# Two reorderings in a gated delta-rule kernel: ScalarE's taps among its Silus, VectorE's join behind the last sums

## The chip, the cores and the metric

One Trainium2 chip, one of its cores. The metric is the device time of one launch in microseconds, as the median of several runs. All data are float32. The engines are TensorE (PE, with its weight loads PEld), VectorE (DVE), ScalarE (ACT), GpSimd (POOL) and SyncE (SP), which only issues DMA transfers. Each engine runs its own list of instructions in the order in which it was written, and the lists are tied together by semaphores.

## The reference

The input is 2 x 512 tokens of 256 features. The layer is an attention part and a feed-forward part, each between two layer norms and added to its input. Cut to the attention part, which the change touches:

```
q, k, v, z, b, a = projections of layernorm(x)         # 16 key heads, 32 value heads of 128
q, k, v = silu(causal convolution over 4 tokens)
q, k = l2norm(q), l2norm(k);  beta = sigmoid(b);  g = -exp(A_log) * softplus(a + dt_bias)
chunks of 64 tokens:
  M = -tril(k_beta @ k.T * decay, -1);  T = inverse(I - M)
  per chunk: vn = T @ v_beta - (T @ (k_beta*exp(g))) @ state
             out = q*exp(g) @ state + (q @ k.T * decay) @ vn
             state = state*exp(g_last) + (k*decay).T @ vn
x = rmsnorm(out * silu(z)) * norm_weight;  y = x @ W_out
```

The kernel works in chunks of 128 tokens, which is the same sum in another grouping. The feed-forward part (8 experts, two chosen, and a shared one) comes after all heads.

## The kernel before, in words

After a prologue the kernel goes through the 16 key heads in `body(n, ...)`, n = 0 to 15; each holds two value heads. The name n stands for the head whose recurrence runs. In the same body the next head, h = n + 1, is prepared (v is projected and convolved, queries and keys are turned to token order, their products made), and of the head n + 2 queries and keys are projected and convolved. Each engine has its own `body` with its own order, written out by hand.

TensorE's results go to eight PSUM banks. Four (`ring_a`) serve projections, transposes, products of queries and keys and the gate z; four (`ring_b`) serve the block inverse, the recurrence and the output. A bank is used again when its last reader has counted up `drained_a` or `drained_b`; TensorE waits for that in `free_a` and `free_b`.

The path of a projection: TensorE makes it (`proj`, L645). ScalarE copies it scaled by the last weight of the convolution (`tap`, L944, into `yqk` for queries and keys or `yv` for v). VectorE adds the other three shifted products (`conv`, L1250, three instructions of 0.75 us) and so drains the bank. ScalarE then applies the Silu in place (`silu`, L950). Banks 0 to 3 of `ring_a` are used by v's four projections (jobs 4 to 7) and next by the four transposes `qk_by_token` (L665). The third of these needs v's third bank drained, the fourth needs the fourth.

The block inverse of a head: the chunk's matrix `nmat` is cut in 16 x 16 blocks. The blocks go through DRAM to one tile, are inverted on VectorE in halves (`invert_halves`, L1301 to L1308), and a block's two halves are joined by two steps of `join_halves` (L1320 to L1329): part 0 makes `corner`, part 1 the corner of the inverse and its turned copy `tblk`. SyncE waits for part 1 and carries the blocks through DRAM into `T0`, `U0` and `U1` (`blocks_back`, L325 to L334). In the next body TensorE merges blocks to 32 (`x16` L599, `u32` L602), to 64 (`x32` L605, `u64` L608) and to 128 (L624, L630), with copies by ScalarE and merges by VectorE (L1346, L1337, L1359) between them.

The recurrence of head n is `recur(n, c)` for c = 0 to 3. On VectorE each call takes a list `between` of things to do between the call's first half (L1369, L1384) and the sums of the local products (L1396). Behind the sums stand GpSimd's gate (L475), ScalarE's square (`out_square`, L1033), VectorE's `out_sum` (L1420), GpSimd's scaling (L484 to L489), and TensorE's transposes (L755) and output products (L767), which VectorE adds to `acc` (`accumulate`, L1429).

Of the kernel before, what the change touches and what calls it, by code (L numbers as in the profile page):

```python
# [115 lines left out]
def build(nc, x_in, w_qkvz, w_ba, conv_w, a_log, dt_bias, norm_w, w_out, router_w, w_gate, w_up, w_down,  # L116
# [4 lines left out]
    with ExitStack() as ctx:  # L121
# [799 lines left out]
        def _(a):  # L921
# [25 lines left out]
            def silu(h, j):  # L947

                drained_from_a(a, h, QKJ if j < 4 else VJ, j % 4)
                a.activation(silu_of(h, j), silu_of(h, j), ACT.Silu).then_inc(s["act_done"], 1)  # L950
# [91 lines left out]

            def body(n, more, most):
                h = n + 1
                if more:
                    tap(h, 4)
                    tap(h, 5)
                merge(n, "x16")
                if more:
                    tap(h, 6)  # L1050
                    tap(h, 7)
                    square(h, 0)
                    square(h, 1)
                merge(n, "x32")
                merge(n, "u64")
                if more:
                    square(h, 2)
                    square(h, 3)
                for step, g in LAST_AT:
                    merge(n, step, g)  # L1060
                recur(n, 0)
                if more:
                    silu(h, 4)
                    silu(h, 5)
                z_silu(n, 0)
                z_silu(n, 1)
                recur(n, 1)
                z_silu(n, 2)
                out_square(n, 0)
                z_silu(n, 3)  # L1070
                if more:
                    silu(h, 6)
                    silu(h, 7)
                recur(n, 2)
                if most:
                    decays(n + 2, 0)
                    tap(n + 2, 0)
                out_square(n, 1)
                if most:
                    decays(n + 2, 1)  # L1080
                out_square(n, 2)
                if most:
                    tap(n + 2, 1)
                recur(n, 3)
                out_by_channel(n, 0)
                out_by_channel(n, 1)
                out_by_channel(n, 2)
                out_square(n, 3)
                if more:
                    v_by_token(h, 0)  # L1090
                if most:
                    tap(n + 2, 2)
                    decays(n + 2, 2)
                    tap(n + 2, 3)
                    decays(n + 2, 3)
                out_by_channel(n, 3)
                if more:
                    for i in range(1, 4):
                        v_by_token(h, i)
                if most:  # L1100
                    for j in range(4):
                        silu(n + 2, j)

            tap(0, 0)
            tap(0, 1)
# [57 lines left out]
        def _(d):  # L1163
# [197 lines left out]
            def recur(n, c, between):  # L1361
                if c:

                    j = RJ["state", c]
                    filled_b(d, n, j)
                    for b in range(B):
                        u = b * CH + c
                        for r in range(R):
                            t = d.scalar_tensor_tensor(w_[:, b, r],  # L1369
                                                       ring_b[j % 4][:, (b * R + r) * D:(b * R + r + 1) * D],  # L1370
                                                       scal[:, S_NEG, u, n * R + r:n * R + r + 1], v[:, u * R + r],
                                                       ALU.mult, ALU.add)
                        if b == 0:
                            t.then_inc(s["w_done"], 1)
                        else:
                            t.then_inc(drained_b[j % 4], 1)
                if c < CH - 1:
                    for b in range(B):
                        u = b * CH + c
                        j = RJ["solve", u]  # L1380
                        if c == 0 and b == 0:
                            d.wait_ge(s["bk_done"], n + 1)
                        d.wait_ge(s["vn_done"], n * (UNITS - B) + c * B + b + 1)
                        d.tensor_tensor(vd[:, b], ring_b[j % 4][:, 0:256].rearrange("p (r d) -> p r d", r=R),  # L1384
                                        bk[:, n % 2, u].unsqueeze(2).to_broadcast([P, R, D]), ALU.mult
                                        ).then_inc(drained_b[j % 4], 1)
                for do in between:
                    do()
                for b in range(B):
                    u = b * CH + c  # L1390
                    j = RJ["local", u]
                    filled_b(d, n, j)
                    cu = core[:, u * R:(u + 1) * R].rearrange("p r d -> p (r d)")
                    if c:
                        drained_from_b(d, n, RJ["state", CH + c])
                        t = d.tensor_tensor(cu, ring_b[j % 4][:, 0:256], qs[:, b].rearrange("p r d -> p (r d)"),  # L1396
                                            ALU.add)
                    else:
                        t = d.tensor_copy(cu, ring_b[j % 4][:, 0:256])
                    t.then_inc(drained_b[j % 4], 1)  # L1400
                if c < CH - 1:
                    for b in range(B):
                        u = b * CH + c
                        j = RJ["update", u]
                        filled_b(d, n, j)
                        if c:
                            drained_from_b(d, n, RJ["update", u - 1])
                            for r in range(R):
                                t = d.scalar_tensor_tensor(st[:, b, r * D:(r + 1) * D],  # L1409
                                                           st[:, b, r * D:(r + 1) * D],  # L1410
                                                           scal[:, S_EGL, u, n * R + r:n * R + r + 1],
                                                           ring_b[j % 4][:, r * D:(r + 1) * D],
                                                           ALU.mult, ALU.add)
                        else:
                            t = d.tensor_copy(st[:, b], ring_b[j % 4][:, 0:256])
                        t.then_inc(drained_b[j % 4], 1)

            def out_sum(n, c):
                d.wait_ge(s["sq2_done"], n * CH + c + 1)
                d.tensor_reduce(ss_out[:, 2 * R * c:2 * R * c + 2 * R],  # L1420
                                sq[:, c % 2].rearrange("p (m d) -> p m d", d=D), AX.X,
                                ALU.add).then_inc(s["ss2_done"], 1)
# [64 lines left out]
            def body(n, more, most):  # L1487
                h = n + 1
                if more:
                    conv(h, 4)  # L1490
                    conv(h, 5)
                merge_u32(n)
                if more:
                    conv(h, 6)
                    conv(h, 7)
                    square_sum(h, 0)
                    square_sum(h, 1)
                merge_t64(n)
                if more:
                    square_sum(h, 2)  # L1500
                    square_sum(h, 3)
                    key_scale(h)
                    decayed(h)
                invert = [lambda: invert_halves(h, 1, 5), lambda: invert_halves(h, 5, HALF), lambda: join_halves(h, 0),
                          lambda: join_halves(h, 1)] if more else [lambda: None] * 4
                recur(n, 0, ())
                recur(n, 1, (invert[0],))
                out_sum(n, 0)
                recur(n, 2, (invert[1],))
                out_sum(n, 1)  # L1510
                recur(n, 3, [lambda: out_sum(n, 2)] + invert[2:4])
                out_sum(n, 3)
                accumulate(n, 0)
                if most:
                    conv(n + 2, 0)
                accumulate(n, 1)
                accumulate(n, 2)
                if most:
                    conv(n + 2, 1)
                    conv(n + 2, 2)  # L1520
                if most:
                    conv(n + 2, 3)
                if more:
                    accumulate(n, 3)
                else:
                    border(n)
# [169 lines left out]
```

## Time and profile before

| what | us |
|---|---|
| median of 3 runs | 1287.83 |
| the runs | 1286.95 to 1288.97 |
| the profiled execution's own time | 1291.72 |
| its span, first to last instruction | 1289.7 |
| PE busy | 1191.7 (92%) |
| VectorE busy | 934.2 (72%) |
| ScalarE busy | 721.2 (56%) |
| GpSimd busy | 407.9 (32%) |
| mean granted clock of TensorE | 0.944 |

The span is what a row's start counts from. The busy time of an engine is that of its instructions; matmuls are pipelined, so PE busy is not PE at its peak. A granted clock of 1.00 is 2.4 GHz and 0.50 is 1.2 GHz; a value between is a stretch with both. The note `[1.51 <-DVE yv L1250]` behind a row says that the engine had been idle for 1.51 us and that a VectorE instruction of L1250 which writes `yv` released it. `bank` stands for all eight banks, `U` and `T` for `U0` to `U2` and `T0`, `T1`.

### The profile page before, as it was taken

How to read it: one execution, taken by the hardware profiler on the slowest of the kernel's cores; microseconds unless marked ns; L12 is line 12 of the kernel's file. 1: busy time of each engine (PE TensorE's matmuls, PEld its weight loads, DVE VectorE, ACT ScalarE, POOL GpSimd, SP SyncE). 2: the span in 40 equal slices, each digit the busy share in tenths (PEclk: the TensorE clock that was granted, in tenths of full speed). 3: DMA queues.
4: the chain of work that ended last, by engine and by line, in shares of the span. 5: the costliest groups of instructions: out<-in, count | busy, mean ns of one | idle time of the engine just before them, and what ended most of it. 6: DMA issues, size and time to landing. Idle time of an engine off the chain costs nothing.

```text
span 1289.7 us, 26094 instructions
## 1 busy us (share of the span) xinstructions
PE 1191.7 (92%) x9720; PEld 906.3 (70%) x9720; DVE 934.2 (72%) x2169; ACT 721.2 (56%) x1658; POOL 407.9 (32%) x436
## 2 busy tenths in 40 slices
PE   6759999999999999999999999999999998969996
PEld 4338777777777686868686878777777777845553
DVE  4868777887787878787878787787878776363444
ACT  2655757575666666666666565758575755332111
POOL 3412334343424243324333233333343414140001
PEclk9889989998989898999999998999999989787998
DMA  1330211212121203030303030212112101300100
GB/s 56 94 74 18 55 37 26 66 17 70 22 68 21 72 18 74 10 83 9 84 9 83 9 74 18 63 30 49 43 38 54 21 18 21 100 1 7 43 25 33
DMA packets 173339, 55.28 MB, mean 43 GB/s; under 512 B 108352, under 2 KB 173120, under 8 KB 173216
## 3 DMA queue, kind: packets, MB, share of 16 engines
q1 hardware_dynamic: 173216, 53.62, 17.8%
q8 instruction: 80, 1.31, 0.4%
q14 instruction: 43, 0.35, 0.1%
HBM read 46.11 MB, written 7.47 MB: 42 GB/s over the span
## 4 chain that ended last, share of the span: by engine, by line
PE 67%; DVE 17%; ACT 12%; issue 2%; SPq 1%; DMA 1%; POOL 1%; POOLq 0%; DVEq 0%; ACTq 0%
PE bank L656 9%; DVE yv L1250 8%; PE bank L645 8%; PE bank L703 6%; PE bank L767 6%; PE bank L689 6%; PE bank L888 6%; PE bank L719 5%; PE bank L733 4%; PE bank L742 3%; ACT v L976 3%; ACT yqk L950 2%; PE bank L624 2%; PE bank L899 2%; PE bank L630 2%; PE bank L665 2%
## 5 line engine op out<-in xcount | busy, mean ns | idle before, releaser
L475 POOL TENSOR_TENSOR Xm<-Xm,gz 128x512 f32<-128x512 f32 x64 | 81.4, 1272 | 297.9 <-DVE Xm L1396 191.1
L1250 DVE SCALAR_TENSOR_TENSOR yv<-bank,convT,yv 128x511 f32<-128x511 f32 (+2 forms) x192 | 140.2, 744 | 43.1 <-ACT yv L944 38.6
L443 POOL TENSOR_TENSOR dec<-dec,below 128x1024 f32<-128x1024 f32 x32 | 74.8, 2361 | 267.9 <-DMA dec<-decay_rows 267.9
L1250 DVE SCALAR_TENSOR_TENSOR yqk<-bank,convT,yqk 128x511 f32<-128x511 f32 (+2 forms) x192 | 140.6, 747 | 6.5 <-ACT yqk L944 2.0
L645 PE MATMUL bank<-xnT,Wqk 128*128 128x512 f32 x256 | 123.7, 607 | 8.2 <-DVE yv L1250 8.2
L645 PE MATMUL bank<-xnT,Wv 128*128 128x512 f32 x256 | 124.4, 611 | 2.3 <-DVE nmat L1286 2.3
L767 PE MATMUL bank<-Wo,xT 128*128 128x256 f32 x512 | 123.1, 384 | 2.2 <-DVE acc L1429 1.3
L656 PE MATMUL bank<-Wz,xnT 128*128 128x256 f32 x512 | 122.5, 383 | 0.0
L767 PEld LDWEIGHTS bank<-Wo,xT 128*128 128x128 f32 x512 | 95.5, 192 | 26.5 <-issue 7.8
L656 PEld LDWEIGHTS bank<-Wz,xnT 128*128 128x128 f32 x512 | 96.0, 193 | 11.9
L1369 DVE SCALAR_TENSOR_TENSOR w_<-bank,scal,v 128x128 f32<-128x128 f32 x192 | 54.1, 345 | 67.8 <-PE bank L703 67.8
L955 ACT ACTIVATE gz<-bank 128x512 f32<-128x512 f32 x64 | 38.3, 598 | 108.1 <-PE bank L656 108.1
L703 PE MATMUL bank<-st,yqk 128*128 128x256 f32 x384 | 90.9, 380 | 2.0 <-DVE st L1409 2.0
L703 PEld LDWEIGHTS bank<-st,yqk 128*128 128x128 f32 x384 | 72.6, 190 | 18.7 <-issue 7.4
L985 ACT ACTIVATE dec<-dec,scal 128x128 f32<-128x128 f32 x256 | 81.1, 392 | 0.2
L689 PE MATMUL bank<-yqk 128*128 128x256 f32 x256 | 80.0, 469 | 0.0
L645 PEld LDWEIGHTS bank<-xnT,Wqk 128*128 128x128 f32 x256 | 47.0, 195 | 45.8 <-issue 33.7
L944 ACT ACTIVATE yv<-bank,convT 128x512 f32<-128x512 f32 x64 | 42.1, 681 | 61.0 <-PE bank L645 61.0
L489 POOL TENSOR_TENSOR Xm<-Xm,rr_out 128x512 f32<-128x512 f32 x64 | 72.9, 1139 | 5.0
L888 PE MATMUL bank<-xnT,yqk 128*128 128x512 f32 x160 | 73.2, 613 | 0.0
L665 PE MATMUL bank<-ident,yqk 128*128 128x128 f32 x256 | 47.2, 330 | 28.0 <-DVE yv L1250 22.0
L733 PEld LDWEIGHTS bank<-vn,attn 128*128 128x128 f32 x512 | 65.8, 192 | 9.8 <-issue 8.1
(195 smaller groups left out, 2498.5 us busy)
## 6 DMA issues: line engine op xcount, KB each, us to landing
dec<-decay_rows SPq DMA_DIRECT2D x32, 512.0 KB, 6.4
Wqk<-L_attn_W_qkvz_dram SPq DMA_DIRECT2D x16, 256.0 KB, 7.5
Wv<-L_attn_W_qkvz_dram SPq DMA_DIRECT2D x16, 256.0 KB, 2.8
Wz<-L_attn_W_qkvz_dram SPq DMA_DIRECT2D x16, 256.0 KB, 2.9
Wo<-L_attn_W_out_dram SPq DMA_DIRECT2D x16, 256.0 KB, 3.2
raw_blocks<-nmat SPq DMA_DIRECT2D x128, 16.0 KB, 1.7
nblk<-raw_blocks SPq DMA_DIRECT2D x16, 128.0 KB, 2.0
inv_blocks<-tblk SPq DMA_DIRECT2D x16, 128.0 KB, 1.7
```

The source lines that it names most:

```text
L443: po.tensor_tensor(rows, rows, below[:].unsqueeze(1).to_broadcast([P, M // 2, P]), ALU.add).then_inc(s["masked"], 1)
L475: po.tensor_tensor(by_chunk(core, c), by_chunk(core, c), by_chunk(gz, c), ALU.mult).then_inc(s["x_gated"], 1)
L645: mm = pe.matmul(ring_a[j % 4][:], w[:, k], xnT[:, k, b * S:(b + 1) * S], start=(k == 0), stop=(k == KT - 1))
L656: mm = pe.matmul(ring_a[c][:, b * 256:(b + 1) * 256], xnT[:, k, u * P:(u + 1) * P], Wz[:, k], start=(k == 0), stop=(k == KT - 1))
L665: mm = pe.transpose(ring_a[i][:, t * P:(t + 1) * P], yqk[:, h % 3, i, t * P:(t + 1) * P], ident[:])
L689: mm = pe.matmul(ring_a[g][:, i * 256:(i + 1) * 256].rearrange("p (x i) -> p x i", x=2), qk[:, 1], qk, start=True, stop=True)
L703: mm = pe.matmul(ring_b[j % 4][:, b * 256:(b + 1) * 256], of_unit(n, u)[:, 1 - x_], st[:, b], start=True, stop=True)
L733: mm = pe.matmul(ring_b[j % 4][:, r * D:(r + 1) * D], attn[parity][:, u * R + r], vn[:, b, r], start=True, stop=True)
L767: mm = pe.matmul(ring_b[j % 4][:, b * 256:(b + 1) * 256], xT[:, (c * B + b) * R + r], Wo[:, r], start=(r == 0), stop=(r == R - 1))
L888: mm = pe.matmul(bank[2 * b + x_][:], w[:, k], xnT[:, k, b * S:(b + 1) * S], start=(k == 0), stop=(k == KT - 1))
L985: t = a.activation(dec2[:, h % 2, m], dec2[:, h % 2, m], ACT.Exp, bias=scal[:, S_G, m // R, at:at + 1])
L1250: t = d.scalar_tensor_tensor(y_[:, back:], ring_a[j % 4][:, 0:S - back], tap_of(TAPS - 1 - back, h, j), y_[:, back:], ALU.mult, ALU.add)
```

## The change

Two places move; no instruction is added or taken away.

```diff
 # ScalarE, body(n, more, most)
                 h = n + 1
-                if more:
+                if more and n == 0:
                     tap(h, 4)
                     tap(h, 5)
                 merge(n, "x16")
...
                 if most:
-                    for j in range(4):
-                        silu(n + 2, j)
+                    silu(n + 2, 0)
+                    tap(n + 2, 4)
+                    silu(n + 2, 1)
+                    silu(n + 2, 2)
+                    tap(n + 2, 5)
+                    silu(n + 2, 3)
 # VectorE, body(n, more, most)
                 out_sum(n, 1)
-                recur(n, 3, [lambda: out_sum(n, 2)] + invert[2:4])
+                recur(n, 3, [lambda: out_sum(n, 2), invert[2]])
+                invert[3]()
                 out_sum(n, 3)
```

On ScalarE, around the border of two bodies, where `yqk` is the tile of queries and keys, `yv` that of v and `Xm` takes the x16 products, there stand before:

```order
L950 ACT_TABLE_LOAD
L950 ACTIVATE yqk<-yqk 128x512 x4
L944 ACTIVATE yv<-bank,convT 128x512 x2
L996 ACTIVATE Xm<-bank 128x4x64 x4
L944 ACTIVATE yv<-bank,convT 128x512 x2
L967 ACTIVATE sq<-bank 128x512 x2
```

and now:

```order
L950 ACT_TABLE_LOAD
L950 ACTIVATE yqk<-yqk 128x512
L944 ACTIVATE yv<-bank,convT 128x512
L950 ACTIVATE yqk<-yqk 128x512 x2
L944 ACTIVATE yv<-bank,convT 128x512
L950 ACTIVATE yqk<-yqk 128x512
L996 ACTIVATE Xm<-bank 128x4x64 x4
L944 ACTIVATE yv<-bank,convT 128x512 x2
```

The first tap of v (a row of L944 that writes `yv`) moved ahead of three Silus (L950), the second ahead of one. In body 0 the order is the old one; the taps that bodies 1 to 14 had at their start now stand at the end of the body before.

On VectorE, at the end of the last chunk's part, where `prod`, `corner`, `ublk` and `tblk` belong to the two joins and `Xm` takes the sums of the local products, there stand before:

```order
L1320 TENSOR_TENSOR prod<-ublk,nblk 128x512
L1325 TENSOR_REDUCE corner<-prod 128x64
L1320 TENSOR_TENSOR prod<-corner,ublk 128x512
L1327 TENSOR_REDUCE ublk<-prod 128x8x8
L1329 COPY tblk<-ublk 128x16x16
L1396 TENSOR_TENSOR Xm<-bank,qs 128x256 x2
L1420 TENSOR_REDUCE ss_out<-sq 128x4
```

and now, with line numbers that are higher by 4:

```order
L1324 TENSOR_TENSOR prod<-ublk,nblk 128x512
L1329 TENSOR_REDUCE corner<-prod 128x64
L1400 TENSOR_TENSOR Xm<-bank,qs 128x256 x2
L1324 TENSOR_TENSOR prod<-corner,ublk 128x512
L1331 TENSOR_REDUCE ublk<-prod 128x8x8
L1333 COPY tblk<-ublk 128x16x16
L1424 TENSOR_REDUCE ss_out<-sq 128x4
```

The two sums of the local products moved ahead of the three instructions of the second join. The lists of TensorE and SyncE are the same as before.

## Rows read from the trace of the kernel before

**Rows 1.** The page: TensorE's busy time, share of span, instructions.

```profile
PE 1191.7 (92%) x9720; PEld 906.3 (70%) x9720; DVE 934.2 (72%) x2169; ACT 721.2 (56%) x1658; POOL 407.9 (32%) x436
```

**Rows 2.** TensorE's waits: who waited <- for whom: total, times, longest.

```profile
PE bank L665 <- DVE yv L1250: 22.0, 16, 1.5
```

**Rows 3.** Timeline of PE: start, length, instruction, count [idle before <- releaser].

```profile
561.08 1.88 PE L645 MATMUL bank<-xnT,Wv 128*128 128x512 f32 x4
...
566.82 2.06 PE L602 MATMUL bank<-U,Xm 64*64 64x32 f32 x64
...
574.57 0.66 PE L665 MATMUL bank<-ident,yqk 128*128 128x128 f32 x4 [1.51 <-DVE yv L1250]
...
633.24 2.06 PE L602 MATMUL bank<-U,Xm 64*64 64x32 f32 x64
...
912.97 0.66 PE L665 MATMUL bank<-ident,yqk 128*128 128x128 f32 x4 [0.44 <-DVE yv L1250]
```

**Rows 4.** The chain that ended last, 560 to 600: start, length, what.

```profile
562.03 2.19 ACT yqk L950 x4
...
575.99 0.76 DVE yv L1250
...
576.79 1.11 PE bank L665 x4
```

**Rows 5.** Timeline of ScalarE.

```profile
564.13 1.24 ACT L944 ACTIVATE yv<-bank,convT 128x512 f32<-128x512 f32 x2
...
565.27 1.20 ACT L996 ACTIVATE Xm<-bank 128x256 f32<-128x256 f32 x4
...
573.69 0.38 ACT L999 ACTIVATE Xm<-bank 32x256 f32<-32x256 f32 x1
```

**Rows 6.** Timeline of VectorE, start of a body.

```profile
562.14 0.68 DVE L1429 TENSOR_TENSOR acc<-acc,bank 128x512 f32<-128x512 f32 x1
...
564.83 4.54 DVE L1250 SCALAR_TENSOR_TENSOR yv<-bank,convT,yv 128x511 f32<-128x511 f32 x6 [2.02 <-ACT yv L944]
```

**Rows 7.** Busy by period: length, PE PEld DVE ACT POOL, clock, DMA, GB/s.

```profile
101.48:168.88 67.40, 65.40 (x653) 51.09 (x651) 54.49 (x125) 47.23 (x108) 24.28 (x24) 1.00 0.21 48
...
910.74:976.28 65.54, 63.18 (x581) 49.12 (x581) 53.07 (x122) 42.78 (x100) 23.37 (x25) 1.00 0.20 46
...
844.41:910.74 66.33, 64.41 (x580) 50.36 (x580) 53.24 (x122) 42.80 (x100) 24.66 (x25) 0.97 0.20 45
...
976.28:1043.22 66.94, 64.59 (x581) 50.35 (x581) 53.35 (x122) 42.78 (x100) 20.81 (x23) 0.97 0.11 21
...
168.88:1043.22 874.34, 848.09 (x7541) 661.44 (x7541) 690.20 (x1574) 556.19 (x1300) 310.76 (x310) 0.96 0.19 43
```

**Rows 8.** The same view of three short stretches.

```profile
101.48:105.61 4.13, 4.03 (x142) 3.48 (x140) 3.99 (x7) 3.81 (x9) 0.00 (x0) 1.00 0.24 67
...
570.62:576.79 6.17, 4.50 (x141) 3.80 (x140) 5.92 (x11) 3.96 (x10) 3.83 (x2) 0.91 0.16 45
...
576.83:578.83 2.00, 2.00 (x7) 1.82 (x8) 1.94 (x5) 1.96 (x5) 0.00 (x0) 0.50 0.00 0
```

**Rows 9.** Timeline of VectorE, last chunk of a body.

```profile
612.40 1.03 DVE L1320 TENSOR_TENSOR prod<-corner,ublk 128x512 f32<-128x512 f32 x1
...
614.43 0.72 DVE L1396 TENSOR_TENSOR Xm<-bank,qs 128x256 f32<-128x256 f32 x2
...
617.26 0.69 DVE L1420 TENSOR_REDUCE ss_out<-sq 128x4 f32<-128x512 f32 x1 [2.10 <-ACT sq L1033]
```

**Rows 10.** DMA queue's timeline; the DMA view's issues (KB each, us to landing).

```profile
620.94 3.74 SPq L334 DMA_DIRECT2D U<-inv_blocks  x8
...
U<-inv_blocks SPq DMA_DIRECT2D x128, 16.0 KB, 2.0
```

**Rows 11.** Timeline of PE around the last body's start.

```profile
1088.39 1.99 PE L767 MATMUL bank<-Wo,xT 128*128 128x256 f32 x8 [1.28 <-DVE acc L1429]
...
1097.26 2.06 PE L602 MATMUL bank<-U,Xm 64*64 64x32 f32 x64 [1.21 <-DMA U<-inv_blocks]
```

## The prediction

> **What bounds the kernel now.** I read the page first, then the waits of TensorE, then the chain that ended last, then one head's timeline, then busy time and clock head by head. The page has PE busy for 92% of the span [rows 1], and of a busy PE the clock matters too. So two things can be won: moments in which PE stands still, and moments in which it runs at half clock.
>
> The waits of PE hold one large entry: 22.0 us in 16 waits of the key transposes (L665) for the convolutions of v (L1250) [rows 2]. In the timeline that is one stall of 1.50 or 1.51 us in each of the bodies n = 1 to 14, and, in the two bodies whose clock was full there, a further 0.44 us at the next transposes [rows 3]. 14 x 1.51 + 2 x 0.44 = 22.0, so it is complete.
>
> The chain of waits says what stands behind it [rows 4]: ScalarE runs four Silus of queries and keys, then the tap of v's first bank, and VectorE starts its convolutions the moment that tap ends (564.83). From there VectorE never pauses: two convolutions, the u32 merges and their transposes, two more convolutions until 576.75 (575.99 + 0.76), and PE goes on at 576.79. VectorE had sat idle for 2.02 us ahead of 564.83 [rows 6], so the four Silus set this stretch, not VectorE's work. The product that the tap reads had been finished long before: PE was on the second product of v by 561.08 [rows 3], and the tap began at 564.13 [rows 5].
>
> The clock: the period, from the stalled transposes of one body to those of the next, is 65.54 us at clock 1.00, 66.33 at 0.97 and 66.94 at 0.97; the 13 periods sum to 874.34 [rows 7], so most are longer still, and only one of them has the full clock. In the body shown the half clock, 1.2 GHz, comes right after the stall: 0.50 in the 2 us from 576.83 [rows 8].
>
> **The change part by part.**
>
> *Taps.* In 14 bodies (n = 0 to 13, felt in n = 1 to 14) the first tap of v goes from behind the fourth Silu to behind the first, the second from behind the fourth to behind the third. Nothing is added: as many taps, Silus and table loads as before. The Silus begin at 562.03 and the tap at 564.13, so a Silu takes 2.10 / 4 = 0.525 us; three Silus fewer ahead of the first tap are 1.575 us. VectorE's first convolution then starts at 564.83 - 1.575 = 563.26. It is free by then: its last add before the wait began at 562.14 and took 0.68 [rows 6]. The second convolution needs the second tap, which now starts at 562.03 + 3 x 0.525 + 0.57 = 564.18 (two taps took 1.14 from start to the next copy, so 0.57 each [rows 5]) and ends about 564.87; the first convolution ends at 563.26 + 2.27 = 565.53, so there is no new wait. The two Silus and the x16 copies behind the taps start where they did, as the sum of work ahead of them is unchanged, at 565.27.
>
> VectorE then reaches the u32 merges at 567.8 instead of 569.37 (564.83 + 4.54). PE makes those four outputs from 566.82 in 2.06 us [rows 3], about 0.5 each: the first at 567.35, the last at 568.9; VectorE asks for the last at about 569.6. No wait. The third convolution ends at 573.0 and PE, which reaches L665 at 574.57 - 1.51 = 573.06, finds its bank free. The stall of 1.51 goes. The fourth ends at 575.2; with the clock full PE would then still wait the 0.4 that it waits now. Gain: 1.575 in heads with the clock full, where VectorE's chain sets the time up to the second of the two transposes, and 1.51 in the others. I take 10 x 1.575 + 4 x 1.51 = 21.8 us; bounds 0 (if the lead were eaten by a wait that I don't see) and 14 x 1.575 = 22.05.
>
> What is late next: the x32 copies of ScalarE end at 573.69 + 0.38 = 574.07 [rows 5], and the u64 products, now from about 573.65 on, need the last of these at about 574.25. That is 0.2 us of slack. Behind them all goes with VectorE, as in the full-clock head.
>
> *Clock.* The 13 periods hold 874.34 - 13 x 65.54 = 22.3 us more than 13 full-clock ones, 1.72 each; the 14th head likewise, 24.0 in all. That is what half clock costs. How much comes back the trace doesn't show for this kernel, but it shows both kinds of stage: body 0, whose taps were not behind Silus, does the same transposes and products in 4.13 us at clock 1.00, without a stall, against 6.17 at 0.91 in the body at 570.62 [rows 8]; and its clock stays at 1.00 for the whole of the 67.4 us that follow 101.48 [rows 7]. With the stall all stages but one fell. Bounds: 0 back, and 24.0 back. One stage without a stall is little evidence, and the small products that stand around the stall stay. I take 10 heads of 14: 10 x 1.72 = 17.2 us. This is the term I know least.
>
> The Trainium skill speaks on both sides here (TensorE: Matmul & The Clock Gate). Its section "HAM oscillation — how this bites in real kernels" blames long waits, longer than any in a head of this trace, so by it removing a short stall would give nothing of the clock back; that is my first rival. Its section "A second HAM failure mode: psum-queue depth-cycling" has short idles between groups of matmuls make the clock swing. The rows side with the second so far.
>
> *The join.* VectorE's second join, 2.03 us from 612.40 to the sums at 614.43, now stands behind the last chunk's two sums (0.72), which can start when the first join is done [rows 9]. The sums come 2.0 us earlier at the most. With them GpSimd's gate, ScalarE's square and VectorE's next reduction, which waited 2.10 us for that square, move up, by less, as each has other work ahead of it. VectorE is then ready earlier at the body's end, where it waits for the tap, now until 563.26: nothing of it reaches PE. Worth 0 in bodies 0 to 13. The price: the join ends 0.72 to 0.8 us later, and with it all that the DMA queue issues behind it, two stores and 16 loads. The last load is issued by 620.94 + 3.74 = 624.68, lands 2.0 us later at 626.7 [rows 10], and is needed by the u32 products at 633.24 [rows 3]: 6.5 us to spare, 0.75 of them spent. Only the last head has no room: there PE already waited 1.21 us for that load (1097.26), since no projections stand between [rows 11]. There the delay comes through in full: +0.7 us. The 1.28 us that PE waits at 1088.39 for an add which is queued behind that reduction shrinks, but the load still ends the later wait. Bounds: 0 to +0.8 once.
>
> **Sum.** -21.8 - 17.2 + 0.7 = -38.3 us. Against the profiled execution (1291.72, span 1289.7) that is 1253.4. The timed runs have a median of 1287.83, 3.9 lower; the saving lies in the heads and applies alike: 1249.5.
>
> **The rivals.**
>
> 1. *The stall goes, the half clock stays.* For it: the 32-row products alone may let the clock fall, and with the half clock falling later, on full-size products, it costs more, as in the period from 976.28 (1.4 over the full-clock one, against 0.8 for the one from 844.41, both at 0.97 [rows 7]). Against it: body 0. It gives -21.1 + 0.7 = -20.4, so 1267.4. Chance 0.17.
>
> 2. *The wait moves to another partner.* The lead of 1.575 is taken by the x32 copies, whose slack is 0.2, or by ScalarE's Silus if they start later than in this trace. Each head would keep, say, half: 14 x 0.8 = 11 us, clock unchanged, 1277. Against it: body 0 passed the same copies with no stall, in 4.13 us. Chance 0.07.
>
> 3. *Slower: the deferred join makes the block inverse late.* One mechanism: the loads of T0 and U0 land after PE has come to the x16 and u32 products, and PE stands still in every head. The slack is 6.5 us, the delay 0.75. Up to 6.5 it costs nothing; each microsecond beyond costs 15. To eat the 38.3 saved the delay would have to be about 9.1, as if the 3.74 us of issue of rows 10 became 12; at 10 us the time is 1249.5 + 3.5 x 15 = 1302. For it speaks only the last head, where the wait exists. Chance 0.03.
>
> 4. *The change doesn't do what it says*, because v's first product isn't ready when ScalarE comes to its tap, and the Silus behind it are held. PE would have to be later by more than a microsecond at the second tap (ready about 563.0, wanted at 564.18). Then nothing is won or lost: 1287. Chance 0.03.
>
> **How the numbers follow.** Forecast 0.70, rivals 0.17, 0.07, 0.03, 0.03. The forecast's own range goes from all of the clock back (-22.05 - 24.0 + 0 = -46, 1241.8) to 4 heads of 14 back (-21.2 - 6.9 + 0.8 = -27.3, 1260.5). Up to the first rival, and with 2 us for the phase of the clock falls elsewhere, the range is 1240 to 1268.5; that leaves rivals 2 to 4 outside. About 0.2%, 2.6 us, is what a measurement can tell from no change. Forecast and rivals 1 and 2 are faster by more: 0.94. The fourth gives 0.03 within 0.2%, the third 0.03 slower.
>
> **What would show it.** Right: the 14 stalls of L665 are gone from PE's waits, or are 0.4 at the second transposes; VectorE's idle time ahead of L1254 (its convolution line then) falls from 2.0 to about 0.4 a head; full-clock periods are about 64.0 us, and most windows over one head show clock 1.00; in the last head the wait for the load of U0 grows from 1.2. Wrong: full-clock periods near 65.5, or stalls at L608 for ScalarE's copies (rival 2); the clock at 0.95 in windows over most heads, with periods of about 65.7 us (rival 1); waits for a load ahead of L599 or L602 in all heads (rival 3); ScalarE idle ahead of its taps among the Silus (rival 4).

## The result and the profile after

The changed kernel took 1244.46 us (median of 4 runs, 1241.10 to 1247.67) against 1288.4 for the one before; the ratio is 0.9651 with a 95% interval of 0.9609 to 0.9693. That is 44 us less, where 38.3 were forecast. (1288.4 is the median of the kernel before in this comparison; the 1287.83 above is that of three of its four runs.) The second measurement of the same kernel, on another occasion, gave 1245.49 and a ratio of 0.9649 (0.9628 to 0.9671). The profiled execution took 1247.67, against 1291.72 before.

The page of the changed kernel, span and busy times:

```profile
span 1245.7 us, 26094 instructions
...
PE 1165.2 (94%) x9720; PEld 888.9 (71%) x9720; DVE 949.5 (76%) x2169; ACT 721.4 (58%) x1658; POOL 413.1 (33%) x436
```

PE's share rose from 92% [rows 1] to 94%: it executes the same instructions in less time. Its waits, with who was waited for, the total, the times and the longest:

```profile
PE bank L665 <- DVE yv L1254: 9.4, 28, 0.6
...
PE bank L602 <- DMA U<-inv_blocks: 3.0, 1, 3.0
```

The entry of 22.0 us [rows 2] is now 9.4, in 28 waits: two in each of 14 bodies. The wait for the load of `U0`, once 1.21 [rows 11], has grown to 3.0.

The order on ScalarE (timeline) at the end of a body:

```profile
475.48 0.63 ACT L950 ACTIVATE yqk<-yqk 128x512 f32<-128x512 f32 x1
476.02 0.67 ACT L944 ACTIVATE yv<-bank,convT 128x512 f32<-128x512 f32 x1
476.59 1.14 ACT L950 ACTIVATE yqk<-yqk 128x512 f32<-128x512 f32 x2
477.63 0.68 ACT L944 ACTIVATE yv<-bank,convT 128x512 f32<-128x512 f32 x1
478.20 0.62 ACT L950 ACTIVATE yqk<-yqk 128x512 f32<-128x512 f32 x1
```

The first tap begins at 476.02, behind one Silu. From the first Silu's start it is 0.54 us, where the four Silus took 2.10 [rows 4, 5]. And PE's timeline in the stage of the transposes:

```profile
484.07 1.04 PE L665 MATMUL bank<-ident,yqk 128*128 128x128 f32 x8
...
486.46 0.66 PE L665 MATMUL bank<-ident,yqk 128*128 128x128 f32 x4 [0.22 <-DVE yv L1254]
487.05 1.22 PE L608 MATMUL bank<-U,Xm 32*32 32x32 f32 x64
488.68 0.66 PE L665 MATMUL bank<-ident,yqk 128*128 128x128 f32 x4 [0.42 <-DVE yv L1254]
```

From the first transposes to the third it is 2.39 us; before it was 3.95 (570.62 to 574.57). The stall at the third is 0.22 and at the fourth 0.42, where it had been 1.51 and, at the full clock, 0.44 [rows 3].

Busy time and clock between the third transposes of one body and those of the next, the columns as in [rows 7]: a body at the full clock, one below it, and all 13 periods.

```profile
422.82:486.46 63.64, 62.79 (x581) 49.12 (x581) 54.03 (x122) 42.78 (x101) 24.68 (x25) 1.00 0.20 47
294.18:359.18 65.00, 64.14 (x581) 50.33 (x581) 54.54 (x122) 42.44 (x100) 24.14 (x24) 0.97 0.20 46
166.54:998.67 832.13, 820.65 (x7540) 642.26 (x7540) 704.10 (x1574) 556.20 (x1301) 317.98 (x312) 0.99 0.20 45
```

The full-clock period fell from 65.54 to 63.64. The 13 periods together fell from 874.34 to 832.13, so by 42.2, and 3 of them show less than the full clock, where 12 did. The stretch ahead of the first period shrank by 2.3, the one behind the last grew by 0.55: 44.0 in all, the difference of the two profiled executions (44.05).

### The profile page after: what moved, and what is told of

The parts are those of the page before. It is cut to its first block, busy times and chain, and to the rows that moved or that the text cites. A ratio compares the mean times of both kernels' runs of the same rounds, so it can differ in the third digit from the quotient of the medians.

```text
span 1245.7 us, 26094 instructions
## 1 busy us (share of the span) xinstructions
PE 1165.2 (94%) x9720; PEld 888.9 (71%) x9720; DVE 949.5 (76%) x2169; ACT 721.4 (58%) x1658; POOL 413.1 (33%) x436
## 4 chain that ended last, share of the span: by engine, by line
PE 66%; DVE 19%; ACT 10%; issue 2%; DMA 1%; SPq 1%; POOL 1%; POOLq 0%; DVEq 0%; ACTq 0%
DVE yv L1254 10%; PE bank L656 9%; PE bank L645 8%; PE bank L703 7%; PE bank L767 6%; PE bank L888 6%; PE bank L719 5%; PE bank L689 5%; PE bank L733 4%; PE bank L742 3%; ACT v L976 3%; PE bank L624 2%; PE bank L899 2%; PE bank L630 2%; DVE U L1350 2%
## 5 line engine op out<-in xcount | busy, mean ns | idle before, releaser
L475 POOL TENSOR_TENSOR Xm<-Xm,gz 128x512 f32<-128x512 f32 x64 | 93.6, 1462 | 265.9 <-DVE Xm L1400 175.4
L767 PE MATMUL bank<-Wo,xT 128*128 128x256 f32 x512 | 122.7, 383 | 2.0 <-DVE acc L1433 1.1
L767 PEld LDWEIGHTS bank<-Wo,xT 128*128 128x128 f32 x512 | 95.7, 192 | 26.2 <-issue 11.1
L955 ACT ACTIVATE gz<-bank 128x512 f32<-128x512 f32 x64 | 38.3, 598 | 108.9 <-PE bank L656 108.9
L944 ACT ACTIVATE yv<-bank,convT 128x512 f32<-128x512 f32 x64 | 43.6, 683 | 60.2 <-PE bank L645 60.2
L645 PEld LDWEIGHTS bank<-xnT,Wv 128*128 128x128 f32 x256 | 45.5, 192 | 37.5 <-issue 34.2
L1019 ACT ACTIVATE qs<-bank,scal 128x128 f32<-128x128 f32 x192 | 55.1, 370 | 26.8 <-PE bank L703 25.4
L1388 DVE TENSOR_TENSOR vd<-bank,bk 128x256 f32<-128x256 f32 x96 | 36.3, 419 | 44.3 <-ACT vn L1026 44.3
```

The lines of the kernel that those rows point to most:

```text
L475: po.tensor_tensor(by_chunk(core, c), by_chunk(core, c), by_chunk(gz, c), ALU.mult).then_inc(s["x_gated"], 1)
L645: mm = pe.matmul(ring_a[j % 4][:], w[:, k], xnT[:, k, b * S:(b + 1) * S], start=(k == 0), stop=(k == KT - 1))
L767: mm = pe.matmul(ring_b[j % 4][:, b * 256:(b + 1) * 256], xT[:, (c * B + b) * R + r], Wo[:, r], start=(r == 0), stop=(r == R - 1))
```

## Experiments

All are compared with the kernel before on the same chip. "Period" is the time from the third key transposes (L665) of one body to the next.

**Taps alone, join alone.** The change was taken apart. The first kernel has the ScalarE part of the diff, the second the VectorE part.

> The taps among the Silus, the second join where it was before. Theory A (the full-clock period fell by 1.90 us in two parts: 1.57 by the taps, 0.32 by the join, because VectorE's join product of two SBUF operands no longer lies on GpSimd's third scaling, L489, which took 1.46 us before and 1.04 after, and which PE's transposes L755 wait for): the full-clock period is 63.95, L489 in the last chunk 1.46 in bodies 0 to 14, the time about 1248. Rival B (the join is worth nothing, the taps brought all 1.90): period 63.64, time 1244 or a little less, since the last body's load is earlier.

> The second join behind the sums, the taps where they were before. Theory A: full-clock period 65.2, L489 at 1.04 everywhere, the stall of 1.5 at L665 and the half clock as before, time about 1288.4 - 15 x 0.32 + 0.7 = 1284. Rival B: 1288 to 1289, period 65.54.

Taps alone: 1246.85 us, ratio 0.9671 (0.9645 to 0.9697). A full-clock period and all 13:

```profile
489.73:553.67 63.94, 63.02 (x580) 49.07 (x580) 52.94 (x122) 42.62 (x101) 24.48 (x25) 1.00 0.20 47
168.10:1001.64 833.54, 821.12 (x7540) 638.95 (x7541) 689.32 (x1574) 554.21 (x1301) 313.11 (x312) 1.00 0.20 45
```

Join alone: 1285.96, ratio 0.9968 (0.9954 to 0.9982). A period below the full clock, and all 13:

```profile
637.47:705.01 67.54, 65.77 (x581) 51.51 (x581) 54.26 (x122) 42.63 (x100) 23.39 (x24) 0.95 0.19 44
168.23:1039.68 871.45, 846.95 (x7541) 663.44 (x7541) 704.47 (x1574) 554.21 (x1300) 315.76 (x311) 0.96 0.19 43
```

With the taps alone eight of the 13 periods are 63.94 to 63.96, 0.3 above the 63.64 that is commonest with both; four more at clock 1.00 are 64.02 to 64.31, as the trace of both has 64.00 and 63.90 among its own. The join alone takes the longest kind of period from 67.90 to 67.54, and leaves the clock at 0.96; none of its 13 periods has the full clock, so the 65.2 that was expected can't be read. GpSimd's third scaling (L489) took 1.46 in 15 bodies with the taps alone, and 1.04 in all with the join alone. So the full-clock gain of 1.90 a body (65.54 to 63.64) is 1.59 for the taps and, as what is left, 0.31 for the join. The interval of the join alone ends below 1: rival B, which gives it nothing, is out. The forecast had given it nothing too.

**Why the join matters.** In the kernel before, GpSimd's scaling of the third chunk began in the middle of VectorE's join product (612.40 to 613.43, [rows 9]). GpSimd's timeline and then PE's:

```profile
612.88 1.46 POOL L489 TENSOR_TENSOR Xm<-Xm,rr_out 128x512 f32<-128x512 f32 x1
615.29 1.27 POOL L475 TENSOR_TENSOR Xm<-Xm,gz 128x512 f32<-128x512 f32 x1 [0.95 <-DVE Xm L1396]
```

```profile
612.47 1.89 PE L767 MATMUL bank<-Wo,xT 128*128 128x256 f32 x8
614.49 0.63 PE L755 MATMUL bank<-ident,Xm 128*128 128x128 f32 x4
```

In the changed kernel the product begins in the middle of GpSimd's scaling instead. GpSimd's timeline, VectorE's and PE's:

```profile
203.96 1.04 POOL L489 TENSOR_TENSOR Xm<-Xm,rr_out 128x512 f32<-128x512 f32 x1
204.96 2.08 POOL L475 TENSOR_TENSOR Xm<-Xm,gz 128x512 f32<-128x512 f32 x1
```

```profile
203.37 0.83 DVE L1400 TENSOR_TENSOR Xm<-bank,qs 128x256 f32<-128x256 f32 x2
204.11 1.80 DVE L1324 TENSOR_TENSOR prod<-corner,ublk 128x512 f32<-128x512 f32 x1
...
207.74 0.69 DVE L1424 TENSOR_REDUCE ss_out<-sq 128x4 f32<-128x512 f32 x1 [0.45 <-ACT sq L1033]
```

```profile
203.56 1.89 PE L767 MATMUL bank<-Wo,xT 128*128 128x256 f32 x8
205.29 0.60 PE L755 MATMUL bank<-ident,Xm 128*128 128x128 f32 x4
```

Now the scaling takes its 1.04, but the product takes 1.80 instead of 1.03 and the gate behind it (L475) 2.08 instead of 1.27. In these rows whoever comes second is held up by the other. Before, the one held up was the scaling, for which PE's transposes (L755) waited: they began 2.02 us after the output products ahead of them (L767), and now 1.73. What is held up now has slack: VectorE comes to its next reduction before the square is ready and waits 0.45 us for it, where it had waited 2.10 [rows 9].

Whether it is the two SBUF operands, or the place or length of the join, is what the next kernel asks. It leaves the product of the second join out and puts a second reduction there (the two instructions are shortened here).

```diff
 # join_halves, second part, in the old place
-                ds.did(d.tensor_tensor(pv, left..., right..., ALU.mult))
-                ds.wait()
+                ds.did(d.tensor_reduce(ublk[:, 0:HALF, HALF:BLK], pv, AX.X, ALU.add))
+                ds.wait()
```

> The kernel before, order unchanged; the second join's product (two SBUF operands, 1.03 us) is replaced by a reduction (one operand, 0.69), so that product is left out of the inverse. If the two engines get in each other's way at SBUF when VectorE reads two operands: L489 in the last chunk is 1.04, PE's transposes of chunk 2 start 1.73 after the output product ahead of them instead of 2.01, full-clock period 65.2. If the length of VectorE's work or the late sums slowed GpSimd: L489 stays at 1.46 and the period at 65.5.

One run: 1284.26 us, so the time says little and the trace has to. GpSimd, VectorE and PE in the same stage:

```profile
609.98 1.04 POOL L489 TENSOR_TENSOR Xm<-Xm,rr_out 128x512 f32<-128x512 f32 x1
```

```profile
609.50 0.69 DVE L1321 TENSOR_REDUCE ublk<-prod 128x64 f32<-128x512 f32 x1
...
611.17 0.73 DVE L1403 TENSOR_TENSOR Xm<-bank,qs 128x256 f32<-128x256 f32 x2
```

```profile
609.58 1.89 PE L767 MATMUL bank<-Wo,xT 128*128 128x256 f32 x8
611.31 0.60 PE L755 MATMUL bank<-ident,Xm 128*128 128x128 f32 x4
```

The scaling overlaps VectorE's two reductions of one operand and takes 1.04 in all 64 cases. (Again no period of the 13 has the full clock, so the expected 65.2 can't be read.) The transposes start 1.73 behind the product, though the sums (L1403, at 611.17) stand where they stood. So it is the product with two operands in SBUF that held GpSimd. The Trainium skill has this rule (SBUF — State Buffer, section "SBUF: two separate sides"): a VectorE instruction with two SBUF inputs and a GpSimd instruction that reads SBUF exclude each other, and the later one waits. These rows agree in both directions: 1.04 became 1.46 for the scaling, 1.03 became 1.80 for the product.

**What let the clock fall.** The forecast laid it to the stall. The next kernel is the kernel before with repeated products in its stall, which the real projection then overwrites; nothing else moves.

```diff
 # proj(h, j)
+                if j == 7:
+                    pe.matmul(ring_a[j % 4][:], w[:, 0], xnT[:, 0, b * S:(b + 1) * S], start=True, stop=True)
+                    pe.matmul(ring_a[j % 4][:, 0:S // 2], w[:, 0], xnT[:, 0, b * S:b * S + S // 2], start=True, stop=True)
                 for k in range(KT):
```

> The kernel before, with 1.42 us of repeated full-size products ahead of v's last projection (its result is overwritten by the real one), which fill PE's stall of 1.51 at L665 without moving VectorE's chain. Theory C (the stall, with the small products around it, is what lets the clock fall): the stall is 0.1, the full-clock period stays 65.5, but at most 5 of 14 periods show a clock under 1.00, and the time is 1288.4 - 17 + 2 = 1273. Rival D (the clock comes back for another reason in the changed kernel, as the place of the products in time): 12 or more of 14 periods below 1.00 and a time of 1288 to 1292.

Measured: 1272.62, ratio 0.987 (0.9846 to 0.9894). A full-clock period, one below, and all 13:

```profile
434.93:500.44 65.51, 64.29 (x584) 49.80 (x585) 52.99 (x122) 42.63 (x101) 23.52 (x25) 1.00 0.20 46
565.95:632.95 67.00, 65.78 (x584) 50.87 (x585) 53.37 (x122) 42.65 (x101) 23.77 (x25) 0.97 0.19 45
169.55:1029.02 859.47, 843.30 (x7593) 653.03 (x7593) 690.80 (x1574) 554.23 (x1301) 312.73 (x311) 0.99 0.19 43
```

With 1.05 us more of PE's work in every body, the kernel is 17 us faster. The fill was expected to take 1.42 of the 1.51; it took 1.05, and 0.46 stayed. The full-clock period is 65.5, as before; but 5 of the 13 periods are below the full clock and no longer 12. Theory C gave 1273. So about 17 us can be had with no shorter chain at all, by giving PE full-size work in this stage. The fill does two things, though, and this run can't part them: it takes away standing still, and it puts full-size products close to the small ones.

**The next bound.** Three kernels ask what is left. In `tap_first` v's first tap goes ahead of the first Silu as well; `last_old` puts body 14's join back in its old place; the third has both.

> The changed kernel with v's first tap ahead of the first Silu too, and so ahead of the table load for the Silus (1.28 us). Theory E (the chain ScalarE's tap -> VectorE's convolutions -> L665 still sets 0.22 + 0.42 us of stall a body; behind it stand ScalarE's x32 copies, which end 1.06 us after PE comes to the first of the two transposes): VectorE's wait of 0.7 for the tap goes, the first stall goes, the second falls to 0.2 or less, the full-clock period falls from 63.64 to about 63.2, the time to about 1238. Rival F (the copies are the bound already): period 63.6, a new wait at L608, time 1244.

> The changed kernel with the old place of the second join in body 14 alone, the one whose loads PE waits for. If the deferred join alone made that wait 3.0 instead of 1.2 us: the wait at L602 is about 1.5, and the time 1 to 1.5 us lower, 1243. If the load is late for its own sake (5.2 us of issue): the wait stays at about 3 and the time at 1244.5.

> Both edits of the two runs above. Theory E: 1236.5, the lowest of all. Rival F: 1243.

They took 1244.37 (ratio 0.9654, 0.9626 to 0.9682), 1242.49 (0.9645, 0.9601 to 0.9690) and 1244.42 (0.9649, 0.9614 to 0.9684). The three intervals overlap that of the changed kernel, so the traces have to tell. VectorE with the tap first:

```profile
538.06 4.72 DVE L1254 SCALAR_TENSOR_TENSOR yv<-bank,convT,yv 128x511 f32<-128x511 f32 x6
543.12 1.41 DVE L1350 SCALAR_TENSOR_TENSOR U<-bank,block_row,U 128x64 f32<-128x64 f32 x6 [0.34 <-PE bank L602]
```

Its wait for the tap, 0.7 us a body in the changed kernel, is gone, and another has come: 0.34 us for PE's u32 products, ahead of the merges. The full-clock period is 63.61, and 63.64 without the edit. Theory E named the x32 copies as the next partner and rival F too; both are wrong. From the u32 products to the fourth transposes it is 8.42 us in the changed kernel (480.26 to 488.68) and 8.39 with the tap first (542.42 to 550.81): VectorE's merges and two convolutions behind these products set the stall, all but independent of the tap. The taps had been moved just far enough.

With the old join in body 14 the wait for the load is 0.79 instead of 2.99, and 1.06 with the old join everywhere. So the deferred join costs about 2 us there, once. The time doesn't show it: the runs of `last_old` go from 1238.02 to 1248.04, so 1243 and 1244.5 both fit.

**Opening the loop.** VectorE's third convolution goes ahead of the merges, PE's third transposes ahead of x32. This is an edit of `tap_first_last_old`, so its two edits are in it too; the diff shows what comes on top.

```diff
 # VectorE                         # TensorE
     conv(h, 5)                        qk_by_token(h, 1)
+    conv(h, 6)                   +    qk_by_token(h, 2)
 merge_u32(n)                      merge("x32")
-    conv(h, 6)                   -    qk_by_token(h, 2)
     conv(h, 7)                    merge("u64")
```

> The kernel with both last edits (v's first tap ahead of the first Silu; body 14's join in its old place), and besides VectorE's third convolution of v ahead of the u32 merges, TensorE's third key transposes ahead of the x32 products. The last runs leave VectorE idle for 0.34 us ahead of the u32 merges, waiting for PE's u32 products: by that theory G the loop u32 products -> merges -> two convolutions -> transposes sets the two stalls (0.2 + 0.4 us), and one convolution fewer in it opens the loop. Then VectorE does not wait ahead of the merges, the stall at the fourth transposes is 0.2 or less, and the full-clock period falls from 63.61 to 63.2 or 63.3, the time by some 4 us. If instead the merges, now 2.2 us later, hold the x32 products: waits of PE at L605 for L1341 of about 0.3 us a body, period 63.6 or above, and no gain.

> The changed kernel once more, on the same chip as the run above, for a comparison within one chip: 1244 plus or minus 2.

It took 1256.4, ratio 0.9735 (0.9714 to 0.9756), on a chip where the changed kernel took 1245.49: 11 us slower, which no expectation had. `tap_first_last_old`, the kernel that it was made from, had taken 1244.42 on another chip (ratio 0.9649). A full-clock period, one below, and all 13, here from the fourth transposes of a body to the next fourth, as the first three stand together; then PE's timeline in this stage:

```profile
429.74:493.31 63.57, 62.88 (x585) 49.29 (x581) 53.93 (x122) 42.69 (x101) 25.48 (x25) 1.00 0.21 47
688.68:753.67 64.99, 64.31 (x584) 50.50 (x581) 54.35 (x122) 42.68 (x101) 25.14 (x25) 0.97 0.21 46
169.29:1013.36 844.07, 835.07 (x7546) 653.85 (x7541) 705.56 (x1574) 554.97 (x1301) 316.68 (x311) 0.98 0.20 44
```

```profile
553.92 1.47 PE L665 MATMUL bank<-ident,yqk 128*128 128x128 f32 x12
555.32 0.69 PE L605 MATMUL bank<-T,nmat 32*32 32x32 f32 x32
556.26 0.69 PE L605 MATMUL bank<-T,nmat 32*32 32x32 f32 x32 [0.24 <-DVE T L1340]
556.88 0.69 PE L608 MATMUL bank<-U,Xm 32*32 32x32 f32 x32
557.81 0.69 PE L608 MATMUL bank<-U,Xm 32*32 32x32 f32 x32 [0.24 <-ACT Xm L998]
558.46 0.66 PE L665 MATMUL bank<-ident,yqk 128*128 128x128 f32 x4
```

No stall of L665 is left, and the full-clock period is even a little shorter, 63.57; PE waits 0.24 twice instead, in the small products, as the expectation's second half had it. The loss is the clock's: 12 of 13 periods are below the full clock, against 6 in `tap_first_last_old`, 3 in the changed kernel and 4 in its repeat, and the mean granted clock of all five runs (0.954 to 0.959) is below that of every run of these kernels (0.961 to 0.973). PE stands still for less time in this stage than in the changed kernel (0.48 against 0.64) or in `tap_first_last_old` (0.59), yet the clock falls in nearly every body. What differs is the order: the three sets of transposes stand together at 553.92, and from 555.32 to 558.46 there is nothing but products of 32 rows, with the two waits among them. So the amount of standing still doesn't decide by itself; the order of the work counts. That it is the stretch with little full-size work is the reading that the next kernel tries.

**Spreading the small products.** If so, the opposite order should keep the clock.

```diff
 # TensorE                         # ScalarE
     qk_by_token(h, 0)                 square(h, 0)
+merge_step(n, "x32", 0)          +merge(n, "x32", 0)
     qk_by_token(h, 1)                 square(h, 1)
-merge("x32")                     -merge(n, "x32")
+merge_step(n, "x32", 1)          +merge(n, "x32", 1)
     qk_by_token(h, 2)
```

> The changed kernel with body 14's join in its old place, and the small x32 products (L605) no longer in one block: TensorE goes transposes 0, first half of x32, transposes 1, second half, transposes 2; ScalarE copies in the same order. The same work on every engine. Theory H (a stretch in which small products follow one another with little full-size work between lets the clock fall, whether PE stands still in it or not, as in conv_ahead): at most 1 of 14 periods below clock 1.00, the full-clock period stays at 63.6, the time is 1243 - 5 = 1238. Rival I (the standing still is what counts, the 0.2 + 0.4 us left): 3 to 5 of 14 as before, 1243.

> The run last_old once more, on the same chip as spread: 1243 plus or minus 2, 3 to 5 of 14 periods below the full clock.

Measured: 1238.43 us (1237.03 to 1239.71), ratio 0.9606 (0.9587 to 0.9625), and without the spreading 1241.7 (0.9625, 0.9604 to 0.9647). PE's timeline, then a period and all 13, from the first transposes of a body to the next first:

```profile
546.37 0.60 PE L665 MATMUL bank<-ident,yqk 128*128 128x128 f32 x4
546.90 0.69 PE L605 MATMUL bank<-T,nmat 32*32 32x32 f32 x32
547.52 0.66 PE L665 MATMUL bank<-ident,yqk 128*128 128x128 f32 x4
548.11 0.69 PE L605 MATMUL bank<-T,nmat 32*32 32x32 f32 x32
548.74 0.66 PE L665 MATMUL bank<-ident,yqk 128*128 128x128 f32 x4
549.33 1.36 PE L608 MATMUL bank<-U,Xm 32*32 32x32 f32 x64
550.96 0.66 PE L665 MATMUL bank<-ident,yqk 128*128 128x128 f32 x4 [0.27 <-DVE yv L1258]
```

```profile
482.74:546.37 63.63, 63.15 (x582) 49.23 (x580) 54.05 (x122) 42.79 (x100) 24.66 (x24) 1.00 0.20 47
164.16:992.05 827.89, 821.10 (x7541) 639.92 (x7540) 703.22 (x1574) 556.40 (x1300) 319.81 (x312) 1.00 0.20 45
```

No period is below the full clock, and the full-clock period is still 63.63, as VectorE's chain sets it. The number of theory H was met to 0.4 us, but three things keep it from showing the theory. The gain over `last_old_again`, 3.3 us, is of the size of its two remaining falls (65.05 and 64.99, 1.4 each), and the intervals of the two ratios overlap. The spreading also took standing still away: PE's waits in this stage are 0.27 here, not the 0.61 of `last_old_again`, so rival I would have fewer falls as well. And one trace is little: with the taps moved and the old order of x32, seven traces have 1 (`taps_only`), 2, 3, 3, 4, 4 and 6 falls in 13 periods. This is the fastest kernel of the study, and its five runs lie within 2.7 us.

The falls also come in step. In the changed kernel they are in the 3rd, 7th and 11th of the 13 periods, every fourth body; with the filled stall from the 4th on in every third (4, 7, 10, 13); in `conv_ahead` in all but the fifth. So it seems to matter too when the stage comes, and not only what is in it. No run moved one without the other, and how many falls a given order has stays open to that extent.

## Why the prediction came out as it did

The time, 1244.5, lies in the range and 5 us below the number. Point by point:

- *Which chain.* Right. The four Silus ahead of the tap set the stall; three fewer took 1.56 out of the way from the first transposes to the third (forecast 1.575), and the taps alone 1.59 out of the full-clock period. In 14 bodies that is 22.3, forecast 21.8. With the taps alone VectorE's wait ahead of its first convolution of v is 0.45, forecast about 0.4; with the join too it is 0.72. The stall of 0.4 at the fourth transposes stayed, as said; 0.22 at the third, where none was forecast, because PE came 0.27 earlier (VectorE's transposes no longer split the x32 products).
- *What is late next.* Wrong. I named the x32 copies with 0.2 us of slack. It is PE's u32 products, which I had worked through and called "no wait": the next 0.7 us of lead ran into them at once, as `tap_first` showed. It cost the sum nothing.
- *The clock.* The size was close: 22.3 - (832.13 - 13 x 63.64) = 17.5 us came back in 13 periods, forecast 17.2 for 14, and 3 of 13 were left where I let 4 of 14. That closeness was in part luck: 10 heads of 14 was a choice and not worked out, and traces with the same order of x32 have anything from 1 to 6 falls in 13. The cause was half right. With two thirds of the stall filled most of the clock comes back (`filled_stall`), but the stall is not all: `conv_ahead` has less standing still than the changed kernel and falls nearly always. The result by the reading that only long waits cost clock, 1267.4, didn't come; the reading by short idles points the right way, but the amount of idle time alone doesn't order these kernels: with 0.48 us of it in this stage the clock fell in 12 of 13 periods, with 0.64 in 3. What makes it fall is not settled further than that.
- *The join in bodies 0 to 13.* This is the step that failed. I had given it 0, since its sums lead nowhere near PE. It gave 0.31 a body, 4.3 us in 14, most of the 5.7 by which the forecast fell short; `join_only`, whose last body lost 1.6 of that again, was 4.2 us faster than the kernel before (by its interval 2.3 to 5.9). The chain that I followed (sums, gate, square, reduction) didn't carry it; it is the scaling, freed from a collision with the join's product. The sign stood in the trace of before (L489 at 1.46 in the third chunk, 1.04 in the others), and I didn't ask why.
- *The join in the last body.* The mechanism was right, its size wrong: the wait grew by 1.8, not 0.7. The bound of 0.8 held only the two sums ahead of the join. In body 14 the join's last copy ends 4.51 us after the start of the reduction that makes `corner`, and 2.91 before, so 1.6 later: the product became 0.77 longer by the same collision, and the copy behind it took 0.63 instead of 0.39.
- *Rivals.* 1 (no clock back) and 2 (wait moved, half kept) didn't come about. Of 3, the slower one, the single case in the last body did. 4 found nothing to show for it.

What stays open, besides what lets the clock fall: how the stage behind the last head changes from run to run. From the last third transposes to the end it is 247.0 us in the changed kernel's trace, 243.8 in that of `last_old_again` and 240.7 in that of `spread`, with differing stretches of half clock in it. The runs of one kernel lie 3 to 10 us apart, and part of that may come from there; no run tested it.

## What to carry to other kernels

Read the periods of a loop by granted clock before you price a change: here two fifths of the gain were clock, and it moved with the order of small and full-size products, not only with stalls. If the same instruction takes 1.46 us in one place and 1.04 in others, ask which neighbour it collides with before you call a move free. When a wait on another engine goes, test by moving it further than needed: the first 1.5 us were worth 22, the next 0.7 nothing.

## What the runs showed of the hardware that I had not expected

- TensorE's clock fell to 1.2 GHz in 12 of 13 periods of `conv_ahead`, where TensorE stood still for 0.48 us in a stretch of 3.1 us with nothing but 32-row products, and in none of the 13 of the one trace of `spread`, where half of these products alternated with 128-row transposes and it stood still for 0.27 us. What of this lets the clock fall stays open. A fall costs 1.4 us (65.05 against 63.63, `last_old_again`).
- More work made the kernel faster: 1.05 us of repeated full-size products a body, with nothing else moved, took 17 us off.
- VectorE's product of two SBUF operands and GpSimd's scaling or gate hold each other up, and the later one pays: 1.04 became 1.46, 1.27 became 2.08, and VectorE's 1.03 became 1.80. A reduction of one operand in the same place left the scaling at 1.04.
